# W1's first raw halves loaded in slot 58 of attention, and GpSimd's first W1 sums moved into the FFN block

## The edit

In slot 58 of the last batch row SyncE also loads the first raw halves of W1's groups 2 and 3, into two quarter regions that attention no longer reads. The four loads of groups 2 and 3 that were issued in slot 4 of `END` are gone; both halves of these groups are now loaded in the FFN block, ahead of groups 4 to 7. GpSimd's eight sums of groups 0 and 1 move from the end of the attention block into the FFN block, six ahead of its four powers and one behind each of the first two. The split of ring place 8 moves into the FFN block with them, ring place 13 is made later by ScalarE, and the lists of the `END` slots are ordered anew.

```diff
 def load_w1(sp, hand, W1, s):
-    ...
+    for half in range(2):
+        load_half(sp, W1, raw_half(hand, s, half), s + half * 8, hand.w1_raw[s])
+def early_half(hand, s):
+    return (hand.first_products if s == FIRST_GROUPS else hand.first_blocks)[:, 3, :]
+def make_sum(pool, hand, s, k):            # sum k of make_sums, with its waits
+    ...
 # SyncE, attention: slot 58 of the last row (W1_AT), behind the loads of groups 0 and 1
-                    if mode == END and slot == 4:
-                        pv_done.wait(sp, b, NT - 1)
+                        hand.x1_made.wait(sp, NC - 1)
                         for s in range(FIRST_GROUPS, EARLY):
-                            load_w1(sp, hand, W1, s)
+                            load_half(sp, W1, early_half(hand, s), s, hand.w1_early[s - FIRST_GROUPS])
 # GpSimd, attention
-                    hand.zT_done.wait(pool, NC - 1)
-                    for s in range(FIRST_GROUPS):
-                        make_sums(pool, hand, s)
 # ScalarE, attention
-                    if (mode, slot) in ((LAST, TURN_AT + 1), (END, 0), (END, 3)):
+                    if (mode, slot) in ((LAST, TURN_AT + 1), (END, 3)):
-                        for n in (0, 1) if mode == LAST else (2,) if slot == 0 else (3,):
+                        for n in (0, 1) if mode == LAST else (2, 3):
                             take_columns(act, hand, 0, n)
-                    if mode == END and slot == 3:
+                    if mode == END and slot == 6:
                         for k in range(4):
                             ...
                             high_columns(act, hand, k)
-                        for r in MADE[:FIRST_MADE] if slot == 0 else MADE[FIRST_MADE:WR - 1]:
+                        for r in range(EARLY) if slot == 3 else range(EARLY, 2 * EARLY):
                             w1_high(act, hand, r)
 # VectorE, attention
-                    if mode == END and slot == 3:
+                    if mode == END and slot == 8:
                         for k in range(4):
                             low_columns(dve, hand, k)
-                    if mode == END and slot == 2:
-                        for r in MADE[:FIRST_MADE]:
+                    if mode == END and slot == 4:
+                        for r in range(EARLY):
                             w1_low(dve, hand, r)
-                for r in MADE[FIRST_MADE:WR - 1]:
+                for r in range(EARLY, 2 * EARLY):
                     w1_low(dve, hand, r)
 # SyncE, FFN
-            for s in range(EARLY, NS):
+            for s in range(FIRST_GROUPS, NS):
 # ScalarE, FFN
             make_w2(0)
+            w1_high(act, hand, 2 * EARLY)
             for t in range(NT - 1):
                 normalize(act, hand, z_second(t), 1, t)
-            for r in range(WR - 1, FIRST_PARTS):
+            for r in range(WR - 1, FIRST_PARTS - 1):
                 prod.wait(act, r - WR)
                 w1_high(act, hand, r)
             take_columns(act, hand, 1, 0)
             ...
             take_columns(act, hand, 1, 3)
+            prod.wait(act, FIRST_PARTS - 1 - WR)
+            w1_high(act, hand, FIRST_PARTS - 1)
             first_product(EARLY - 1)
 # GpSimd, FFN
+            hand.zT_done.wait(pool, NC - 1)
+            make_sums(pool, hand, 0)
+            for k in range(2):
+                make_sum(pool, hand, 1, k)
             for t in range(NT):
                 power(pool, hand, half_pow, NT + t)
+                if t < 2:
+                    make_sum(pool, hand, 1, 2 + t)
+            hand.z_last.wait(pool, 0)
             make_w2(0)
 # VectorE, FFN
             first_product(2)
+            w1_low(dve, hand, 2 * EARLY)
             sum_columns()
```

More of the change, by code:

```diff
@@ L153, in __init__ @@
         self.w1_raw = [sem(f"w1_raw{s}") for s in range(2 * NC)]
+        self.w1_early = [sem(f"w1_early{s}") for s in range(EARLY - FIRST_GROUPS)]
         self.s_done, self.w1_hi, self.w1_lo, self.hh_done, self.hl_done, self.z_last = (count(n) for n in (
@@ L180 @@
 EVENT = {product: k for k, product in enumerate(SEQUENCE)}
[L182 to L185, removed]
 SPLITS = [(N_A11, 0, 0), (N_A12, 0, 2), (N_A11, 1, 1), (N_A12, 1, 3)]
@@ L245, in give_moments, with raw_half, has_early_half @@
     dve.tensor_scalar(hand.var_eps[:, j:j + 1], hand.mean_var[:, j, 1:2], EPS, None, ALU.add).then_inc(hand.var_done.sem, 1)
+def raw_half(hand, s, half):
+    return hand.w1_first[:, 2 * s + half, :] if s < FIRST_GROUPS else hand.g1[:, 2 * s + half, :]
+def early_half(hand, s):
+    return (hand.first_products if s == FIRST_GROUPS else hand.first_blocks)[:, 3, :]
+def has_early_half(s, n):
+    return FIRST_GROUPS <= s < EARLY and n in (N_A11, N_A12)
 def raw_w1(hand, s, n):
-    first = hand.w1_first[:, 2 * s:2 * s + 2, :] if s < FIRST_GROUPS else hand.g1[:, 2 * s:2 * s + 2, :]
     if n in (N_A11, N_A12):
-        return first[:, 0, (n == N_A12) * 2 * P:][:, 0:2 * P]
+        half = early_half(hand, s) if has_early_half(s, n) else raw_half(hand, s, 0)
+        return half[:, (n == N_A12) * 2 * P:][:, 0:2 * P]
     if n == N_A22:
-        return first[:, 1, 2 * P:]
+        return raw_half(hand, s, 1)[:, 2 * P:]
     return w1_sums(hand, s)[:, (N_S1, N_S2, N_S3, N_S4).index(n), :]
@@ L260, in w1_sums, with load_half @@
     return (hand.y2 if s else hand.g0).rearrange("p a (n f) -> p (a n) f", n=2)
+def load_half(sp, W1, to, f, done):
+    sp.dma_start(to.rearrange("p (c f) -> p c f", c=4), W1[:, f * P:(f + 1) * P].rearrange("(c p) f -> p c f", p=P))\
+        .then_inc(done, 16)
 def load_w1(sp, hand, W1, s):
-    NC = 4
-    to = hand.w1_first if s < FIRST_GROUPS else hand.g1
     for half in range(2):
-        f = s + half * 2 * NC
-        sp.dma_start(to[:, 2 * s + half, :].rearrange("p (c f) -> p c f", c=NC),
-                     W1[:, f * P:(f + 1) * P].rearrange("(c p) f -> p c f", p=P)).then_inc(hand.w1_raw[s], 16)
@@ L273, in make_sums @@
-def make_sums(pool, hand, s):
[L276 to L288, removed]
+        load_half(sp, W1, raw_half(hand, s, half), s + half * 8, hand.w1_raw[s])
@@ new lines, in make_sum @@
+def make_sum(pool, hand, s, k):
+    a11, a12, a21, a22 = (raw_half(hand, s, h)[:, d * 2 * P:(d + 1) * 2 * P] for h in range(2) for d in range(2))
+    to = w1_sums(hand, s)
+    if k == 0:
+        pool.wait_ge(hand.w1_raw[s], 2 * 16)
+        if s >= 2:
+            hand.w1_lo.wait(pool, EVENT[s - 1, NW - 1])
+    if k == 1:
+        hand.s_done.wait(pool, 4 * s)
+    if k == 3:
+        hand.s_done.wait(pool, 4 * s + 1)
+    one, other, op = ((a21, a22, ALU.add), (to[:, 0, :], a11, ALU.subtract), (a11, a21, ALU.subtract),
+                      (a12, to[:, 1, :], ALU.subtract))[k]
+    pool.tensor_tensor(to[:, k, :], one, other, op).then_inc(hand.s_done.sem, 1)
@@ L291, in w1_high @@
+def make_sums(pool, hand, s):
+    for k in range(4):
+        make_sum(pool, hand, s, k)
 def w1_high(act, hand, r):
     s, n = SEQUENCE[r]
-    act.wait_ge(hand.w1_raw[s], 2 * 16)
+    act.wait_ge(hand.w1_early[s - FIRST_GROUPS], 16) if has_early_half(s, n) else act.wait_ge(hand.w1_raw[s], 2 * 16)
     if n in (N_S1, N_S2, N_S3, N_S4):
@@ L302, in w1_low @@
     s, n = SEQUENCE[r]
-    hand.w1_hi.wait(dve, MADE_AT[r])
+    hand.w1_hi.wait(dve, r)
     dve.tensor_tensor(hand.w1_ring[:, r % WR, 1, :], raw_w1(hand, s, n), hand.w1_ring[:, r % WR, 0, :].bitcast(F32), ALU.subtract)\
@@ L1241, in body @@
                             high_columns(act, hand, k)
-                    if mode == END and slot in (0, 6):
-                        if slot == 0:
+                    if mode == END and slot in (3, 6):
+                        if slot == 3:
                             hand.y_done.wait(act, NT - 1)
-                        for r in MADE[:FIRST_MADE] if slot == 0 else MADE[FIRST_MADE:WR - 1]:
+                        for r in range(EARLY) if slot == 3 else range(EARLY, 2 * EARLY):
                             w1_high(act, hand, r)
@@ L1687, in product @@
                 bank = FIRST_BANK[s] if s < EARLY and n in (N_A11, N_A12) else X if (s, n) == (0, N_S2) else BANK[n]
-                w1_lo.wait(pe, MADE_AT[r])
+                w1_lo.wait(pe, r)
                 if s == 0:
```

## What the kernel has to compute

```python
def reference(src, src_mask, timestep, attention_bias, ..., theta, phi):   # src (16, 512, 512), 16 heads of 32, D_FF 2048
    emb = silu(sin_emb(timestep)) @ W_ada + b_ada
    scale, shift = split(emb[:, None, :], 2, axis=-1)
    x = ln(src) * (1.0 + scale) + shift
    q, k, v = heads(x @ Wq + bq), heads(x @ Wk + bk), heads(x @ Wv + bv)
    scores = einsum('bhqd,bhkd->bhqk', q / sqrt(32), k) + attention_bias
    probs = softmax(where(src_mask, -inf, scores))
    x = x + (ctx(probs, v) @ Wo + bo)
    h = ln(x) * g2 + beta2
    ff = gelu2(h @ W1 + b1) @ W2 + b2        # gelu2(x) = x * sigmoid(1.702 x)
    x = x + ff
    # every four columns are then turned in pairs by theta and phi
    return rotate(x, theta, phi)
```

## Baseline

| what | value |
|---|---|
| time, median of 3 runs | 469.83 us (469.55 to 471.5) |
| the profiled execution: time | 469.65 us |
| the profiled execution: span of its slowest core (core 5) | 467.7 us |
| spans of the eight cores | 461.5 to 467.7 us |
| granted TensorE clock, mean of each core | 0.966 to 0.973 |
| busy, share of the span: TensorE, VectorE, ScalarE, GpSimd | 90%, 70%, 60%, 60% |
| chain that ended last: the two FFN matmul lines L1755 and L1725 | 17% and 13% of the span |

### Its profile

How to read it: one execution, slowest core, us unless ns; L and a number is a source line. 1 busy time by engine, 2 the same in 40 slices (tenths; PEclk the granted TensorE clock), 3 DMA queues, 4 the chain that set the end, 5 groups by cost and what they waited for, 6 DMA issues and landing times. The chain is left out here.

```text
span 467.7 us, 6877 instructions; the slowest of 8 cores (461.5 to 467.7 us)
## 1 busy us (share of the span) xinstructions
PE 421.1 (90%) x2120; PEld 303.1 (65%) x2120; DVE 326.3 (70%) x665; ACT 278.8 (60%) x608; POOL 279.3 (60%) x191
## 2 busy tenths in 40 slices
PE   0766989997999999999999979869999999989995
PEld 0133767684777778674656637657877877878874
DVE  2469898667877777684767488996669988752205
ACT  1242696777887877695667765855444564435524
POOL 0268026999996966575991062036777877534553
PEclk9975899999999999999899999989999999999999
DMA  5987089998999999999743036413334322645872
GB/s 139 310 266 251 1 220 274 250 262 210 220 279 259 266 252 291 272 308 300 215 136 90 2 90 180 136 66 114 119 106 135 131 73 69 183 156 179 229 221 90
DMA packets 50936, 85.95 MB, mean 184 GB/s; under 512 B 7634, under 2 KB 16850, under 8 KB 50644
## 3 DMA queue, kind: packets, MB, share of 16 engines
q1 hardware_dynamic: 33764, 52.48, 37.8%
q10 hardware_dynamic: 17136, 33.03, 25.6%
HBM read 61.90 MB, written 12.58 MB: 159 GB/s over the span
## 5 line engine op out<-in xcount | busy, mean ns | idle before, releaser
L925 POOL TENSOR_TENSOR biasm<-biasm,maskb 128x1024 f32<-128x1024 f32 x64 | 138.1, 2177 | 57.4 <-DMA biasm<-in_fside_Bx16xSxS 57.3
L1755 PE MATMUL psum<-w_ring,g_hi 128*128 128x512 f32 x224 | 72.0, 391 | 1.2 <-POOL g_lo L1926 1.2
L1725 PE MATMUL psum<-h_others,w_ring 128*128 128x512 f32 x240 | 61.6, 403 | 5.5 <-DVE columns L2086 3.3
L1086 PE MATMUL psum<-k_rows,q_rows 96*128 96x512 f32 x128 | 61.2, 478 | 0.8 <-DVE negmax L1358 0.8
L1358 DVE CUSTOM_DVE_ANT_0 prob_last<-psum,biasm 128x512 f32<-128x512 f32 x64 | 43.4, 686 | 25.0 <-PE psum L1086 14.6
L1193 ACT ACTIVATE probT<-psum 128x512 f32<-128x512 f32 x64 | 38.1, 595 | 33.0 <-PE psum L1135 20.4
L1725 PEld LDWEIGHTS psum<-h_others,w_ring 128*128 128x128 f32 x240 | 45.5, 192 | 18.6 <-issue 4.9
L1358 DVE CUSTOM_DVE_ANT_0 prob_first<-psum,biasm 128x512 f32<-128x512 f32 x64 | 43.3, 684 | 19.4 <-PE psum L1086 11.5
L1135 PEld LDWEIGHTS psum<-ident,prob_first 128*128 128x128 f32 x256 | 34.9, 141 | 32.6 <-issue 12.1
L1135 PE MATMUL psum<-ident,prob_first 128*128 128x128 f32 x256 | 49.7, 275 | 6.2 <-DVE probT L690 2.1
L1259 ACT ACTIVATE prob_last<-prob_last,negmax 128x512 f32<-128x512 f32 x64 | 45.7, 716 | 10.6 <-DVE negmax L1358 10.5
(11 more groups left out here) (185 smaller groups left out, 846.1 us busy)
## 6 DMA issues: line engine op xcount, KB each, us to landing
biasm<-in_fside_Bx16xSxS ACTq DMA_DIRECT2D x59, 512.0 KB, 6.6
w_parts<-w_ring SPq DMA_DIRECT2D x16, 512.0 KB, 2.9
w_ring<-w_parts SPq DMA_DIRECT2D x16, 512.0 KB, 4.2
turned_out<-in_L_cond_W SPq DMA_DIRECT2D x16, 256.0 KB, 3.4
k_rows<-k_hi SPq DMA_DIRECT2D x56, 64.0 KB, 5.8
q_rows<-q_hi SPq DMA_DIRECT2D x56, 64.0 KB, 6.0
g_later<-in_L_cond_W SPq DMA_DIRECT2D x12, 256.0 KB, 5.1
biasm<-in_fside_Bx16xSxS SPq DMA_DIRECT2D x5, 512.0 KB, 10.0
```

The source lines that it names most:

```text
L925: pool.tensor_tensor(tile, tile, maskb[:, 2 * half:2 * half + 2, :], ALU.add).then_inc(masked.sem, 1)
L1086: pe.matmul(ps_score[:, (TL * sb_ + n) % NS, :], stacked[0][sg % 2][:, sj % GH, si * P:(si + 1) * P], stacked[1][sg % 2][:, sj % GH, :], s ...
L1725: mm = pe.matmul(hand.psum[:, bank, :], w1r[:, r % WR, w, cols], part_of_h(hand, h, n, c), start=(c == 0 and k == 0 and not onto), stop=(c ...
L1755: mm = pe.matmul(ps_out[:, t, :], part_of_g(low, k)[:, cols], w2r[:, k % VR, w, :], start=(m == 0 and n == 0), stop=(m == NF - 1 and n == 2))
```

## On the chip

Faster: a run takes 0.93% less time than it did.

| what | before | after |
|---|---|---|
| median of 14 runs each | 471.17 us | 468.1 us |
| ratio after to before, 95% interval | | 0.9907 (0.9878 to 0.9936) |
| profiled execution: time; span of core 5 | 469.65; 467.7 us | 473.94; 465.0 us |
| TensorE idle at the block boundary, eight cores | 2.38 to 2.87 us | 0.30 us |
| FFN start to the first product on the later columns (`h_others`) | 17.4 us (four cores), 18.5 to 18.6 us (four) | 16.8 us (all) |

The account below looks back on a forecast made before the run. It took the block boundary to bind, held open by VectorE's last ring parts waiting on late raw W1. 469.83 - 2.1 (boundary) - 0.6 (FFN gaps) + 0.2 (delay) gave 467.3 us, with 465.9 to 469.2 holding it 8 times in 10.

Parts of the forecast that it names:

- the end of the attention block: At the attention-to-FFN boundary: VectorE's last ring part holds the block open; TensorE's own end would close it, saving 2.1 us.
- Those ring parts were held by the raw W1 of groups 2 and 3: End of attention: ScalarE waited 1.68 us for the last raw W1; loading the halves in slot 58 removes that wait.
- The forecast's way to the other side: FFN block: sums contend with VectorE's additions and statistics, delaying all four powers by about 3 us, to 470.5 us.
- The 0.2 us that it charged: FFN block: 0.2 us of delay from GpSimd's six sums before its first power, two between powers, and ring place 8.
- The gain inside the FFN block: Second batch row's columns: without ring place 13 ahead, TensorE's gaps of 0.32 and 0.40 us close, worth 0.6 us.
- the gain stayed, as forecast: Later in the kernel: TensorE is nearly saturated, so the gain stays.

## Looking back

### Why the time came out as it did, step by step

**The main cause of the measured outcome is that GpSimd's W1 sums no longer run beside VectorE's last work in attention.** Of the 3.7 us gained by stages, 2.2 us came at the block boundary, and there 1.49 of the 2.09 us on a core came back when the sums alone were put back. The second cause is ring place 13, worth 1.27 us.

The prediction put the end of the attention block rightly on VectorE, which ended 2.1 us behind TensorE's own end, and its size for that step was right: TensorE's idle time at the boundary fell from 2.39 to 0.30 us. Its reason was the step that failed, "Those ring parts were held by the raw W1 of groups 2 and 3". With the first halves loaded early and nothing else changed, the idle time stayed at 2.38 to 2.40 us and the ratio was 0.9999 (0.9959 to 1.0038). VectorE's rows of the kernel before show why: not one idle time from 268.98 to 279.40 us, but four low columns in 4.61 us that take 2.49 without the sums beside them. ScalarE's wait of 1.68 us for a load was real and off the path; the load bound on three of eight cores only, by 0.3 to 0.5 us. So the size of this step was right by luck: the change moved the sums together with the loads, and the loads that the prediction credited would have gained nothing measurable without them. With the sums moved alone, four ring parts that took 3.61 us took 1.43, and TensorE still idled 0.95 to 1.66 us, as ScalarE waited for the load: the loads were the next to bind. So neither part of the change gives the whole step alone. The 0.60 us between 1.79 us (the changed kernel with the sums put back) and 2.39 us (the kernel before with the loads alone) belong to the new lists and to ring place 8, whose part on VectorE took 0.41 us; they were not parted further.

The forecast's way to the other side was that the sums would contend with VectorE's additions and statistics in the FFN block and delay the powers by about 3 us, to 470.5 us (3 us on 467.3 would be 470.3). They don't contend: each sum takes 0.72 to 0.75 us there, the additions 0.69 us as before, and the first power comes 4.66 us behind FFN start in both kernels. The additions read one operand from PSUM and the statistics read one tensor; the ring parts and low columns, which were stretched, read two operands from SBUF. The Trainium skill (SBUF — State Buffer, Who interferes with whom) states this: "A DVE instruction with two SBUF inputs contends with a GpSimd instruction that reads SBUF", and one with at most one SBUF input, outside its two-port modes, does not. The trace agrees: four ring parts take 3.61 us beside the sums and 1.42 without, additions 0.69 us in both cases. A single SBUF operand is no guarantee, as the trace also shows: VectorE's normalization of the last tile, which reads one 128x512 tensor, took 1.50 us beside a GpSimd instruction of 1.29 us and 0.55 us without it. The prediction saw this risk where it wasn't and missed it where it was being removed. The 0.2 us that it charged for GpSimd's sums and ring place 8 in the FFN block measured 0.17 us for the sums; the part of place 8 there was not measured alone.

The gain inside the FFN block was mis-sized: 0.6 us forecast for two short waits of TensorE that ring place 13 caused, 1.27 us measured by putting place 13 back. The mechanism was right: with place 13 behind the columns, no wait is left among those 54 matmuls. The sum counted the idle times shown, 0.32 and 0.40 us, and a wait costs more than that. Five products in a row take 6.92 us from the first start to the start behind them (286.37 to 293.29 after); before, with the wait of 0.32 us among them, 7.51 us (289.61 to 297.12). That is 0.59 us for a wait that shows 0.32. Most of the difference is lost overlap: a single matmul takes 0.40 us and 24 in a row 5.63, so they start about 0.23 us apart, while the idle time shown begins only at the end of the last one: 0.32 + 0.40 - 0.23 gives 0.49 us.

The clock is the part the prediction left out. In the profile before, the granted clock fell to half (1.2 of 2.4 GHz) right behind the boundary on four of eight cores, after TensorE had idled there for 2.4 to 2.8 us (core 4: clock 0.50 from 277 to 280 us), and eight matmuls took 5.2 to 5.4 us instead of 3.67. On those cores FFN start to `h_others` was 18.5 to 18.6 us instead of 17.4, so 1.1 us more. After the change it fell there on none. Over all profiles it fell on 6 of 24 cores whose idle time was 2.38 us or more, and on none of 40 whose idle time was 1.8 us or less; when TensorE was kept at work across the same boundary in the kernel before, on none of eight. That ties the fall there to the idle time, but the runs do not show why it came on one core and not on another, and the mean worth (0.57 us in the profile before, 0.29 over the 24 cores) is loose. Some or all of it goes back. Behind the later wait of 2.6 us every kernel has cores that fall to half clock. Mostly the next wait on VectorE hides that, but on two cores after it came past that wait, and the stretch took 17.0 us instead of 15.75, which is 0.3 us in the mean; with TensorE kept at work across the boundary it did so on four of eight, 0.6 us in the mean. So the clock belongs to the account of the stages, and a net gain from it is not shown.

In sum the stages give 2.2 us at the boundary (mean idle 2.53 to 0.30), 1.2 us up to `h_others` (17.97 to 16.79, the clock in it), 0.4 us up to the first W2 matmul (16.43 to 16.06, with those two cores) and nothing behind: 3.7 us, against a forecast of 2.5 and a measured 3.0 to 5.7 us. The forecast time of 467.3 us lies only 0.8 us from the measured median of 468.1, but the gain was missed by 1.9 us (2.5 for 4.4): the forecast started from 469.83 us, and the kernel before measured 471.17 us over 14 executions. That the time came so near is in part luck. TensorE is nearly saturated behind there, and the gain stayed, as forecast. Attention itself differs by several us from core to core and run to run, and the time is that of the slowest core, so the stages are known better than the total.

### What to carry to other kernels

When an engine seems held by a load, look at the rows of the engine that ends last: if they show no idle time, the load isn't it, and one group of equal instructions that takes 3.61 us here and 1.42 there names the neighbour that slows it. Move GpSimd's work on SBUF operands to where VectorE reads PSUM or takes statistics, and check each instruction form in the trace, since the normalization with a single SBUF tensor was stretched too. Price a short TensorE wait by the distance between the products on either side, not by the idle time shown, and count what a longer idle time can do to the clock behind it.

### What the runs showed of the hardware

- Contention between VectorE and GpSimd works both ways: low columns 4.61 for 2.49 us, four ring parts 3.61 for 1.43 us, sums up to 1.23 for 0.72 us.
- A normalization on VectorE that reads one SBUF tensor took 1.50 us beside a GpSimd instruction and 0.55 us without.
- Two short waits of TensorE cost 0.59 and 0.68 us where the trace shows 0.34 and 0.43 us of idle time (place 13 put back).
- Behind an idle time of 2.4 to 2.9 us a half-clock stretch followed on some cores (6 of 24), at a cost of 1.1 to 1.2 us each.
- The end of one block and start of the next cost TensorE 0.30 us at least, in the three kernels where TensorE itself came last (the changed one, with place 13 put back, and with TensorE kept at work).
